# Unmasked attention stage of a four-layer graph network: order of the products of the next stage, form of the f1 rows, source of the first exponential

**Profile.** The page is one execution under the profiler, slowest core; times in us unless marked ns, Lnnn a source line. Parts: engine busy times, 40 slices in busy tenths (PEclk is TensorE's granted clock), DMA queues, the critical chain, the costliest instruction groups (busy, mean ns, idle before and its releaser), DMA issues.

```text
span 252.6 us, 4740 instructions; the slowest of 8 cores (249.2 to 252.6 us)
## 1 busy us (share of the span) xinstructions
PE 224.4 (89%) x1710; PEld 171.1 (68%) x1710; DVE 189.5 (75%) x483; ACT 163.0 (64%) x295; POOL 24.2 (10%) x58
## 2 busy tenths in 40 slices
PE   6779989989799878789986899989999999689991
PEld 6533423445364667689974799967888888469990
DVE  2699688999999785899984999820785424399965
ACT  2258599678887755499954798753412423559993
POOL 1510600000001032000130000310000000000041
PEclk9999799999999997999999999999999999999999
DMA  6998343000054100000000000000000000000002
GB/s 119 261 316 233 93 166 131 38 4 3 0 166 107 63 3 0 0 3 0 3 0 4 0 3 0 4 0 1 0 3 0 0 3 0 0 0 4 0 3 83
DMA packets 4759, 11.46 MB, mean 45 GB/s; under 512 B 384, under 2 KB 2432, under 8 KB 4608
## 3 DMA queue, kind: packets, MB, share of 16 engines
q1 hardware_dynamic: 4736, 11.16, 15.4%
HBM read 10.63 MB, written 0.52 MB: 44 GB/s over the span
## 4 chain that ended last, share of the span: by engine, by line
PE 51%; DVE 19%; ACT 15%; issue 11%; DMA 2%; POOL 1%; DVEq 0%; ACTq 0%; POOLq 0%; SPq 0%
PE psum L876 7%; PE psum L547 6%; PE psum L568 5%; PE psum L1194 4%; DVE gat_y L286 4%; PE psum L1222 3%; PE psum L1217 3%; ACT att_wt L1279 3%; DVE clip_high L757 3%; PE psum L559 3%; PE psum L246 3%; PE psum L524 3%; DVE att_wt L1391 2%; PE psum L679 2%; ACT gat_pr L432 2%
## 5 line engine op out<-in xcount | busy, mean ns | idle before, releaser
L1391 DVE SCALAR_TENSOR_TENSOR att_wt<-att_wt,clip_high 128x1024 f32<-128x1024 f32 x32 | 37.7, 1220 | 5.5 <-ACT att_wt L1279 5.5
L1279 ACT ACTIVATE att_wt<-psum,bounds 128x1024 f32<-128x1024 f32 x32 | 34.0, 1114 | 6.4 <-PE psum L1194 6.4
L876 PE MATMUL psum<-fc_H,clip_high 128*128 128x257 f32 x128 | 28.8, 380 | 0.0
L876 PEld LDWEIGHTS psum<-fc_H,clip_high 128*128 128x128 f32 x128 | 24.1, 190 | 3.3
L286 DVE CUSTOM_DVE_ANT_0 gat_y<-gat_s2row,nbias 128x1024 f32<-128x1024 f32 x16 | 19.3, 1209 | 6.3 <-ACT gat_s2row L267 6.3
L432 ACT ACTIVATE gat_pr<-gat_t,gat_shift 128x1024 f32<-128x1024 f32 x16 | 18.4, 1149 | 6.3 <-DVE gat_shift L306 6.2
L302 DVE SCALAR_TENSOR_TENSOR gat_t<-gat_s2row,gat_H,gat_y 128x1024 f32<-128x1024 f32 x16 | 20.4, 1278 | 0.0
L1194 PE MATMUL psum<-att_qT,att_kT 32*128 32x256 f32 (+1 forms) x192 | 18.3, 480 | 2.3 <-ACT att_wt L1279 2.2
L524 PE MATMUL psum<-ident,gat_pr 128*128 128x128 f32 x128 | 16.8, 274 | 1.9 <-ACT gat_pr L432 1.9
L137 POOL TENSOR_TENSOR ln_rstd<-ln_var_eps,minus_half 128x2 f32<-128x2 f32 (+1 forms) x13 | 10.3, 789 | 85.3 <-DVE ln_var_eps L124 85.3
L1217 PE MATMUL psum<-att_wt,att_vn 128*32 128x256 f32 (+1 forms) x192 | 17.9, 477 | 0.0
(11 more groups left out here) (176 smaller groups left out, 438.3 us busy)
## 6 DMA issues: line engine op xcount, KB each, us to landing
adj<-in_adjT SPq DMA_DIRECT2D x8, 512.0 KB, 7.8
adj<-in_adj SPq DMA_DIRECT2D x8, 512.0 KB, 3.4
later<-in_later SPq DMA_DIRECT2D x1, 1421.5 KB, 14.1
x<-in_x SPq DMA_DIRECT2D x2, 256.0 KB, 4.3
out_x<-x SPq DMA_DIRECT2D x4, 128.0 KB, 1.8
first<-in_first SPq DMA_DIRECT2D x1, 257.0 KB, 6.4
```

Of the source, the lines that this page charges most:

```text
L876: last = pe.matmul(self.acc(t), self.prT[:, j, t * P:(t + 1) * P], self.H[:, j, 2:W2 + 3], start=(j == 0), stop=(j == NT - 1))
L1279: act.activation(self.wt[:, u % WT_RING, 2 * p:2 * p + 2, :], self.scores[:, 2 * p:2 * p + 2, :], ACT.Exp, bias=self.w["minus_clip"][:], s ...
L1391: dve.scalar_tensor_tensor(out=wt, in0=wt, scalar=LOWEST_WEIGHT, in1=high, op0=ALU.max, op1=ALU.min).then_inc(self.wt_made, 1)
```

**Timings so far.**

| | before |
|---|---|
| median of 3 runs | 254.12 us (253.85 to 255.51) |
| profiled execution, span of the slowest core | 252.6 us (8 cores: 249.2 to 252.6) |
| TensorE (PE) busy | 224.4 us, 89% |
| VectorE (DVE) busy | 189.5 us, 75% |
| ScalarE (ACT) busy | 163.0 us, 64% |
| chain that ended last, by engine | PE 51%, DVE 19%, ACT 15%, issue 11% |
| chain that ended last, the fc weighing's line (L876) | 7% |
| granted TensorE clock over 191.6 to 213.4 us | 1.00 |

**Task.**

```python
def _gat(inp, adj_mask, W, a):
    h = jnp.matmul(inp, W)
    f1 = jnp.matmul(h, a[:F_, 0])
    f2 = jnp.matmul(h, a[F_:, 0])
    e = jax.nn.leaky_relu(f1[:, :, None] + f2[:, None, :], ALPHA)
    if adj_mask is not None:
        e = jnp.where(adj_mask[None, :, :] > 0, e, NEG_INF)
    att = jax.nn.softmax(e, axis=2)
    return jax.nn.elu(jnp.einsum('bij,bjf->bif', att, h))

out = jax.nn.relu(jnp.matmul(x, mlp1_w) + mlp1_b)      # 128 -> 256
residual = out
out = _gat(jax.nn.relu(out), None, W_fc, a_fc)         # 256 -> 256, the class Fc
out = jax.nn.elu(out) + residual
out = jax.nn.relu(jnp.matmul(out, mlp2_w) + mlp2_b)    # 256 -> 128, "o2"
residual = out
out = _gat(jax.nn.relu(out), adj, W_hand, a_hand)      # 128 -> 128, the Gat "hand"
out = jax.nn.elu(out) + residual
x = x + jax.nn.relu(out)
```

**Patch.**

- The f1 rows come from transposes of a broadcast column of H in place of matmuls with the identity; the first eight weights follow the cut of the first half of `F_row`, and the second cut comes behind them.
- The first exponential reads the accumulator in PSUM with the reciprocal as its scale; `v` is made by VectorE behind the cut.
- The transposes gT(t-1) stand before the last two products of weighing t, from t = 3 on.
- mlp2 and o2T go by parts: tiles 0-1, 2-3, 4-5, 6, 7. The hand stage's s2 goes by parts of 2, 3, 2 and 1 tiles, and it, H and the natural o2 (now in halves of 4 tiles) stand behind the last weighing, in banks of their own.
- In the hand stage TensorE's first group of warming transposes is left out, and the first two weighings wait for the natural o2.

```diff
 GATS = 3
+HAND_S2 = ((7, 0, 2), (1, 4, 7), (7, 2, 4), (2, 7, 8))
+HAND_H_BANKS = (3, 7, 1, 2)
 EAGER = 5
...
-    def __init__(self, c, tag, k, kind, x, x_in, x_out, norm, ps, w, nbias, shared, hT=None, hT_made=None):
+    def __init__(self, c, tag, k, kind, x, x_in, x_out, norm, ps, w, nbias, shared, hT=None, hT_made=None,
+                 rows_made=None):
+        self.rows_made = rows_made
         self.k, self.kind, self.x, self.x_in, self.x_out, self.norm = k, kind, x, x_in, x_out, norm
         self.w, self.nbias, self.m = w, nbias, shared
-        self.turned, self.acc, self.prep, self.preps, self.own = ps
+        self.turned, self.acc, self.prep, self.preps, self.own, self.spare = ps
         self.hT = hT if hT is not None else c.sb(f"{tag}_hT", [P, N])
...
     def tensor_H(self, pe, p):
...
             pe.wait_ge(self.H_made, p - self.preps + 1)
-        if self.kind == "hand" and p < self.own:
-            pe.wait_ge(self.s2_made, p + 1)
         for q in range(2):
...
     def tensor_products(self, pe, p):
...
         self.tensor_H(pe, p)
+    def hand_s2_part(self, k):
+        bank, t0, t1 = HAND_S2[k]
+        return self.spare(bank)[:, 0:(t1 - t0) * P], slice(t0 * P, t1 * P)
+    def tensor_hand_s2(self, pe, k, rows_made):
+        dst, cols = self.hand_s2_part(k)
+        pe.wait_ge(self.hT_made, rows_made)
+        if k == 2:
+            pe.wait_ge(self.s2_made, 1)
+        pe.matmul(dst, self.w["s2_wide"][:, self.k, :], self.hT[:, cols], start=True, stop=True).then_inc(self.s2_done, 1)
+    def scalar_hand_s2(self, act, k):
+        src, cols = self.hand_s2_part(k)
+        act.wait_ge(self.s2_done, k + 1)
+        act.activation(self.s2row[:, cols], src, ACT.Copy).then_inc(self.s2_made, 1)
+    def hand_H_bank(self, p):
+        return self.spare(HAND_H_BANKS[p])[:, 0:2 * FE]
+    def tensor_hand_H(self, pe, p):
+        for q in range(2):
+            t = 2 * p + q
+            last = pe.matmul(self.hand_H_bank(p)[:, q * FE:(q + 1) * FE], self.hT[:, t * P:(t + 1) * P],
+                             self.w["later"][:, LATER[f"W{self.k}"]], start=True, stop=True)
+        last.then_inc(self.H_done, 1)
+    def scalar_hand_H(self, act, p):
+        act.wait_ge(self.H_done, p + 1)
+        act.activation(self.H[:, 2 * p:2 * p + 2, :], self.hand_H_bank(p).rearrange("p (t f) -> p t f", t=2),
+                       ACT.Copy).then_inc(self.H_made, 1)
     def scalar_s2(self, act, p):
...
     def tensor_warm(self, pe):
-        pe.wait_ge(self.H_made, PAIRS)
-        for made, count in ((self.y_max, 1), (self.t_made, 1)):
+        if self.kind != "hand":
+            pe.wait_ge(self.H_made, PAIRS)
+        for made, count in ((self.t_made, 1),) if self.kind == "hand" else ((self.y_max, 1), (self.t_made, 1)):
             pe.wait_ge(made, count)
...
             pe.wait_ge(self.out_made, t - 1)
+        elif self.rows_made is not None:
+            pe.wait_ge(self.rows_made, t + 1)
         for j in range(NT):
...
 H_AFTER = {3: 1, 4: 2, 5: 3}
+MLP2_PARTS = ((6, 0, 2), (6, 2, 4), (6, 4, 6), (0, 6, 7), (6, 7, 8))
 class Fc:
...
         for t in range(t0, t1):
-            last = pe.matmul(self.f1_ps[:, t * P:(t + 1) * P], self.H[:, t, 0:1].broadcast_to([P, P]), self.w["ident"],
-                             start=True, stop=True)
+            last = pe.transpose(self.f1_ps[:, t * P:(t + 1) * P], self.H[:, t, 0:1].broadcast_to([P, P]), self.w["ident"])
             if t % HALF_TILES == HALF_TILES - 1:
...
         dve.tensor_scalar(self.mG[:, 1:2], self.G[:], -SLOPE, None, ALU.mult).then_inc(self.mG_made, 1)
+        dve.wait_ge(self.ED_made, 2)
         for k in range(2):
...
             dve.tensor_scalar(self.F_row[:, half], self.F_row[:, half], 1.0, None, ALU.min).then_inc(self.F_cut, 1)
-        dve.wait_ge(self.ED_made, 2)
-        for k in range(2):
             dve.wait_ge(self.F_cut, k + 1)
-            half = slice(k * HALF, (k + 1) * HALF)
             for j in range(NT):
...
                            scale=-STEEP).then_inc(self.F_made, 1)
+    def vector_rden(self, dve, t):
+        dve.wait_ge(self.acc_done, t + 1)
+        dve.reciprocal(self.rden[:, t:t + 1], self.acc(t)[:, W2:W2 + 1]).then_inc(self.rden_made, 1)
     def vector_v(self, dve, t):
         acc = self.acc(t)
-        dve.wait_ge(self.acc_done, t + 1)
-        dve.reciprocal(self.rden[:, t:t + 1], acc[:, W2:W2 + 1]).then_inc(self.rden_made, 1)
-        dve.wait_ge(self.rden_made, t + 1)
+        dve.wait_ge(self.exp1_made, t + 1)
         if t >= 3:
...
     def vector_g(self, dve, t):
+        dve.wait_ge(self.v_made, t + 1)
         dve.wait_ge(self.exp2_made, t + 1)
...
     def vector(self, dve):
...
         for t in range(NT):
-            self.vector_v(dve, t)
-            if t == 2:
+            if t == 3:
                 self.vector_g2T(dve, 0)
+                self.vector_g2T(dve, 1)
             if t >= 3:
                 self.vector_g2T(dve, t - 1)
+            self.vector_rden(dve, t)
             self.vector_cut(dve, t)
-            if t == 2:
-                self.vector_g2T(dve, 1)
+            self.vector_v(dve, t)
             self.vector_g(dve, t)
...
     def scalar_exp1(self, act, t):
-        act.wait_ge(self.v_made, t + 1)
+        act.wait_ge(self.rden_made, t + 1)
         if t >= 3:
             act.wait_ge(self.g_made, t - 2)
-        act.activation(self.ev[:, t % 3, :], self.v[:, t % 3, :], ACT.Exp).then_inc(self.exp1_made, 1)
+        act.activation(self.ev[:, t % 3, :], self.acc(t)[:, 0:W2], ACT.Exp,
+                       scale=self.rden[:, t:t + 1]).then_inc(self.exp1_made, 1)
     def scalar_exp2(self, act, t):
...
         act.activation(ev, ev, ACT.Exp, bias=self.w["minus1"][:]).then_inc(self.exp2_made, 1)
-    def scalar_o2T(self, act, p):
-        act.wait_ge(self.m2_done, p + 1)
-        act.activation(self.o2T[:, p * PW:(p + 1) * PW], self.m2_ps(p), ACT.Relu,
-                       bias=self.w["later"][:, LATER["b2"]]).then_inc(self.o2T_made, 1)
-    def scalar_o2(self, act, p):
-        act.wait_ge(self.nat_done, p + 1)
-        act.activation(self.o2m1[:, 2 * p:2 * p + 2, :], self.m2_ps(p).rearrange("p (t f) -> p t f", t=2), ACT.Identity,
+    def mlp2_part(self, k):
+        bank, t0, t1 = MLP2_PARTS[k]
+        return self.m2_ps(bank)[:, 0:(t1 - t0) * P], slice(t0 * P, t1 * P)
+    def scalar_o2T(self, act, k):
+        src, cols = self.mlp2_part(k)
+        act.wait_ge(self.m2_done, k + 1)
+        act.activation(self.o2T[:, cols], src, ACT.Relu, bias=self.w["later"][:, LATER["b2"]]).then_inc(self.o2T_made, 1)
+    def scalar_o2(self, act, k):
+        act.wait_ge(self.nat_done, k + 1)
+        half = slice(k * HALF_TILES, (k + 1) * HALF_TILES)
+        act.activation(self.o2m1[:, half, :], self.m2_ps(4 + k).rearrange("p (t f) -> p t f", f=F), ACT.Identity,
                        bias=self.w["minus1"][:]).then_inc(self.o2_made, 1)
     def scalar(self, act, hand):
-        for t in range(NT - 1):
+        for t in range(NT):
             self.scalar_exp1(act, t)
...
                 self.scalar_o2T(act, 0)
-            if t == 4:
-                hand.scalar_s2(act, 0)
-                self.scalar_o2(act, 0)
             if t == 5:
-                hand.scalar_H(act, 0)
                 self.scalar_o2T(act, 1)
-            if t == 6:
-                hand.scalar_s2(act, 1)
-                self.scalar_o2(act, 1)
-        self.scalar_exp1(act, NT - 1)
-        hand.scalar_H(act, 1)
-        self.scalar_exp2(act, NT - 1)
         self.scalar_o2T(act, 2)
-        hand.scalar_s2(act, 2)
         self.scalar_o2T(act, 3)
-        self.scalar_o2(act, 2)
-        hand.scalar_s2(act, 3)
-        hand.scalar_H(act, 2)
-        self.scalar_o2(act, 3)
-        hand.scalar_H(act, 3)
+        hand.scalar_hand_s2(act, 0)
+        hand.scalar_hand_s2(act, 1)
+        self.scalar_o2T(act, 4)
+        hand.scalar_hand_s2(act, 2)
+        hand.scalar_hand_s2(act, 3)
+        for p in range(PAIRS):
+            hand.scalar_hand_H(act, p)
+        for k in range(2):
+            self.scalar_o2(act, k)
     def tensor_weigh(self, pe, t):
...
                              stop=(j == NT - 1))
+            if t >= 3 and j == NT - 3:
+                self.tensor_gT(pe, t - 1)
         last.then_inc(self.acc_done, 1)
     def tensor_gT(self, pe, t):
...
         last.then_inc(self.gT_done, 1)
-    def tensor_mlp2(self, pe, p):
-        pe.wait_ge(self.g2T_made, 2 * p + 2)
-        if 1 <= p < PAIRS - 1:
-            pe.wait_ge(self.o2_made, p)
+    def tensor_mlp2(self, pe, k):
+        dst, cols = self.mlp2_part(k)
+        pe.wait_ge(self.g2T_made, MLP2_PARTS[k][2])
+        if k in (1, 2, 4):
+            pe.wait_ge(self.o2T_made, k if k < 4 else 3)
+        if k == 3:
+            pe.wait_ge(self.v_made, 5)
         w2 = self.w["later"][:, LATER["w2"]].rearrange("p (c n) -> p c n", c=2)
         for c in range(2):
```

(55 more changed lines are left out.)

**Predicted.** The prediction took TensorE, then one serial chain up to the hand stage's first maximum, as the bound. Savings 1.3 + 1.5 + 0.5 + 1.4 - 0.4 = 4.3 us gave 249.8 us, range 248.7 to 251.5 us.

**Effect.** Run time went down by 1.5%.

The changed kernel takes 250.66 us in the median (249.88 to 250.67, 4 runs) against 254.17 us for the kernel before (253.85 to 255.51, 4 runs). The ratio is 0.9848, with a 95% interval of 0.9821 to 0.9875: 3.2 to 4.6 us faster, at 254.17 us.

What follows compares the result with a forecast made beforehand.

Steps and rivals of the forecast that it cites:

- This term: Between the weighings: two s2, two nat and one H leave, one gT moves in; 1.5 us saved.
- the f1 transposes: Ahead of the weighings: eight f1 rows by transposes instead of matmuls save TensorE 8 x 0.16 = 1.3 us.
- The exponential from PSUM: Behind the last weighing: v (0.48 us) leaves the serial chain as the exponential reads PSUM; 0.5 us saved.
- The rival, gT (the transposes of g) blocking TensorE's queue inside a weighing: Late g costs 0.5 us in each of five weighings, exposed work behind them 3 us: 255.3 us; no separate chance given.
- The tail: 1.5 us forecast (0.5 + 1.4 - 0.4): Behind the last weighing: v out saves 0.5 us, the very end's smaller work 1.4, extra s2 copies return 0.4.
- The last pair by tiles: At the very end, one tile instead of two passes mlp2, o2T and s2, H and nat behind: about 1.4 us.
- H and nat out of this path: At the very end H and nat stand behind s2; counted within the 1.4 us, without a size of its own.
- The 0.4 us given back for ScalarE's extra copies: In the tail, more s2 and their copies (0.39 us each) crowd ScalarE; about 0.4 us lost.
- VectorE's earlier weights: Ahead of the weighings, VectorE's weights begin about 0.6 us earlier, the first half no longer waiting for the second cut.
- The hand stage: From its first maximum VectorE paces it, unchanged; ScalarE's first exponential may start late, but VectorE doesn't wait for it soon.

**Why the prediction was right, and where its steps missed.**

The forecast was 249.8 us (248.7 to 251.5), faster by 4.3 us; measured were 250.66 us, 3.5 us faster in the medians and 3.8 us in the profiled stage.

**The main cause** is that a whole stage ran at TensorE's pace, with products in it that nobody was waiting for. Taken out from between the weighings, two s2, two nat and one H shorten five weighings by 1.53 us (21.92 to 20.39). With two of the s2 and the H put back alone, that stretch grew by 1.31 us, the tail did not get shorter by anything, and the kernel took 251.68 us. The two nat that left (0.44 us) and the gT that came in (0.22 us) were not tried alone. This term was forecast as 1.5 us. The rest comes in two parts of like size: 1.08 us ahead of weighing 3 and 1.18 us in the tail.

**The start of the stage: the size was off and the reason incomplete.** The forecast gave the f1 transposes 8 x 0.16 = 1.3 us, on its own. The time of a transpose was taken from another place (0.11 us), that of a matmul from the first pair of f1 rows (0.55 us for two). That pair takes 0.27 us as transposes, so it saves 0.14 us a row, and the other six save 0.11 each: 0.28 + 0.68 = 0.96 us, which is just how much earlier the first weighing starts. And those 0.96 us would not have been had by the transposes alone. With them alone in the kernel before, weighing 3 started 0.38 us earlier and the kernel took 253.79 us: TensorE stood 0.54 us before the transpose of g for tile 1. Two chains of nearly equal length run side by side from the first column product to weighing 3: TensorE's products (17.95 us, measured where nothing made them wait), and VectorE's weights followed by two rounds of the elementwise chain (18.24 us). The second was the longer one already in the kernel before, where TensorE stood 0.3 us for g of tile 1. So TensorE's saving was counted on the chain that did not end last. The exponential from PSUM shortens the one that did. Both together, and nothing else, brought 1.13 us there.

**The exponential from PSUM: forecast as a tail term of 0.5 us, in truth the condition of two others.** The tail is 0.41 us shorter with it in the kernel before, and 0.46 us longer without it in the changed one. But with the exponential reading v again in the changed kernel, the stretch to weighing 3 also grew by 0.93 us (0.75 us by the same exchange next to the transposes alone) and the weighings by 0.47 us, 1.86 us in all, and the kernel took 251.89 us. This is the step that failed: the terms were added as if independent. The sum survived, as all of the parts were in the change.

**The rival, gT (the transposes of g) blocking TensorE's queue inside a weighing, was a real mechanism that lay about a quarter of a microsecond away.** In the changed kernel every gT(2) to gT(6) takes its 0.22 us, but the forecast had not worked out the margin, so that none waits was partly luck. With v in the chain g comes 0.48 us later and two of the five take 0.44 us, so 0.48 - 0.22 = 0.26 us were to spare. The trace agrees with a sentence of the Trainium skill, "PSUM — Partial Sum Buffer", section "Engine vs sequencer instructions", that "MATMULs start and complete in program order": in the slower variant no product of the weighing passes the waiting transpose.

**The tail: 1.5 us forecast (0.5 + 1.4 - 0.4), 1.18 us measured.** The last pair by tiles was put at 1.4 us and is worth 0.84, found by making the pair whole again (tail 5.98 us, 251.48 us). The forecast took H and nat out of this path as well, but the chain of the kernel before has neither of them ahead of the last copy of s2row. The 0.4 us given back for ScalarE's extra copies were 0.07 at most: with the pair whole the tail is 5.98 us, against 5.91 in the kernel before with the f1 transposes and the PSUM exponential. So 0.41 + 0.84 - 0.07 = 1.18 us.

**VectorE's earlier weights** were mentioned as 0.6 us and left out of the sum. They start 0.76 us earlier, but all 16 end only 0.29 us earlier; the transposes alone bring 0.37 us at both ends. The new place of the second cut brought nothing at weighing 3 (17.16 us with it, 17.11 us without).

**The hand stage** was said to be paced by VectorE and left alone: 32.92 against 32.87 us. ScalarE's first hand exponential did start later behind the wide o2 copies, 3.07 us after the first maximum against 2.79, and VectorE did not wait for it.

**What to carry to other kernels.**

Where one engine is busy in every microsecond of a stage, each product in it that the next step does not need costs its full time (1.31 us for three here), while behind the stage, where that engine waits for a serial elementwise chain, the same products were free: fill the holes of the tail, not the stage. Before adding up gains, ask which of two neighbouring chains ends last; here a part worth 0.96 us on its engine brought 0.38 us until another part shortened the longer chain, and 0.79 us afterwards. An operation put into the middle of an in-order queue needs the slack of its input written down, since a later edit can eat it: here 2.6 us of products stood against 2.05 us of chain, and only about half of that difference was to spare, as the load of the transpose's weights waits for the same input.

**What the runs showed of the hardware.**

- In one stream a float32 128x128 transpose costs TensorE 0.11 us and a float32 matmul that does the same 0.22 us, one record against two, although the mean duration of one record is nearly the same for either kind (276 and 280 ns for the f1 rows). The Trainium skill, "TensorE: Matmul & The Clock Gate", section "Part 4: PE-mode transpose", states about 275 ns for a 128x128 bf16 transpose in one kernel; the duration of the float32 record here is the same (273 ns, median of gT), but the chain shows that the cost in a stream is 0.11 us.
- The first exponential got longer by reading PSUM with a scale column, 475 ns against 416 ns from SBUF without one. It isn't the PSUM: operations of 128x256 from PSUM with no column take 374 to 385 ns, those with a bias or scale column 455 to 475 ns, and the second exponential, from SBUF with a bias column, 508 ns. So the column costs some 90 ns and the PSUM source saves some 30 to 40. By the table of the Trainium skill, "VectorE: DVE Perf Modes", section "The TRN2 errata", a ScalarE operation from PSUM takes 52 cycles less than one from SBUF, at 1.2 GHz an estimate of 43 ns; the 33 ns between 508 and 475 ns here (one with a bias column, the other with a scale column) agree with it roughly.

```profile
L867 ACT ACTIVATE fc_ev<-fc_ev,minus 128x256 f32<-128x256 f32 x8 | 4.1, 508 | 2.9 <-DVE fc_ev L826 2.9
L300 ACT ACTIVATE gat_s2row<-psum 128x256 f32<-128x256 f32 x8 | 3.1, 384 | 5.2 <-PE psum L250 5.1
```

- The slowest core is decided ahead of this stage by dips of the granted clock, which differ from core to core in one execution. Between 60 and 120 us core 1 of the changed kernel was granted 0.94 of the full clock and core 7 all of it, and the first column product of this stage starts at 173.19 us on the one and 170.17 us on the other; from there to the hand stage both take the same 42.7 us. In the view of all cores of the changed kernel (span, clock):

```profile
core 1: 248.8 us, clock 0.976
...
core 7: 245.8 us, clock 0.999
```

In the kernel before, a core at 0.999 took 249.7 us, 3.9 us more than the one above. So a core without a dip shows the same gain as the stretches do.
